# One ring of eight PSUM banks in place of four banks and a fixed group of four, with new merge and tail orders

## The diff under test

All eight banks become one tensor and one ring. A single result takes the next bank of the ring; a group of four heads takes the next aligned four (banks 0 to 3 or 4 to 7), and skips what lies before them. A group's four banks are freed two by two, by its two readers' counts. From the attention's last projection on, one aligned four is kept for the tail, and singles go round in the other four. The step orders of the merge and of the tail are both replaced; the steps themselves and their number (24 warm steps among them) stay.

```diff
 C_STEPS = [
     ("c_dt", 0), ("c_expert", 0), ("c_expert", 1), ("c_dt", 1), ("c_conv", 0), ("c_conv", 1), ("c_diag", 0),
-    ("c_conv_bc",), ("c_diag", 1), ("c_diag", 2), ("c_diag", 3), ("c_mix", 0), ("c_z",), ("c_decay", 0), ("c_mix", 1),
-    ("c_expert", 2), ("c_expert", 3), ("c_decay", 1), ("c_rows",), ("c_weight", 0), ("c_mix", 2), ("c_decay", 2),
-    ("c_mix", 3), ("c_weight", 1), ("c_weight", 2), ("c_expert", 4), ("c_expert", 5), ("c_decay", 3), ("c_weight", 3),
-    ("c_weight", 4), ("c_state", 0), ("c_y", 0), ("c_mix", 4), ("c_state", 1), ("c_expert", 6), ("c_state", 2),
-    ("c_weight", 5), ("c_weight", 6), ("c_state", 3), ("c_state", 4), ("c_expert", 7), ("c_state", 5), ("c_state", 6),
-    ("c_state", 7), ("c_squares", 0), ("c_weight", 7), ("c_out", 0), ("c_mix", 5), ("c_rstd", 0), ("c_y", 1),
-    ("c_squares", 1), ("c_mix", 6), ("c_mix", 7), ("c_gate",), ("c_out", 1), ("c_rstd", 1), ("c_end", 0),
-    ("c_end", 1),
+    ("c_diag", 1), ("c_diag", 2), ("c_diag", 3), ("c_conv_bc",), ("c_expert", 2), ("c_mix", 0), ("c_expert", 3),
+    ("c_decay", 0), ("c_mix", 1), ("c_z",), ("c_decay", 1), ("c_rows",), ("c_mix", 2), ("c_mix", 3), ("c_weight", 0),
+    ("c_expert", 4), ("c_decay", 2), ("c_weight", 1), ("c_expert", 5), ("c_expert", 6), ("c_state", 0),
+    ("c_weight", 2), ("c_state", 1), ("c_weight", 3), ("c_state", 2), ("c_mix", 4), ("c_weight", 4), ("c_y", 0),
+    ("c_state", 3), ("c_weight", 5), ("c_decay", 3), ("c_mix", 5), ("c_mix", 6), ("c_weight", 6), ("c_weight", 7),
+    ("c_expert", 7), ("c_state", 4), ("c_squares", 0), ("c_state", 5), ("c_mix", 7), ("c_state", 6), ("c_rstd", 0),
+    ("c_state", 7), ("c_y", 1), ("c_out", 0), ("c_gate",), ("c_squares", 1), ("c_out", 1), ("c_rstd", 1),
+    ("c_end", 0), ("c_end", 1),
 ]
...
 MERGE = (
-    "ww00waww1100a110a1a11a001www10w0ww1ww10ww0a10aw110a1aww011a01a010a11a01w10a10a101a001aw1001ww10a1a00"
-    "aw0010a1010a10a10a01010ac010101w"
+    "w0a0ww110wwa1w1a01a110a0011wwwa100ww1wwww010w101a01a0a101aa1010a11a01a01001a10a01a1001010w1w0ww10w10"
+    "1a010a10a0a01a0w1a0a10acww010101"
 )
...
-NBANK = 4
+NBANK = 8
...
-        quad = ctx.enter_context(nc.psum_tensor("quad", [128, HG * 512], F32))
-        WORK = [ctx.enter_context(nc.psum_tensor(f"bank{i}", [128, 512], F32)) for i in range(NBANK)]
-        MAXB = [quad[:, 0:512], quad[:, 512:1024]]
-        EXPB = [quad[:, 1024:1536], quad[:, 1536:2048]]
+        banks = ctx.enter_context(nc.psum_tensor("banks", [128, NBANK * 512], F32))
+        WORK = [banks[:, i * 512:i * 512 + 512] for i in range(NBANK)]
...
+        def next_turn():
+
+            at = turn[0]
+            while at % NBANK in kept:
+                at += 1
+            return at
...
         def bank_free(name):
-            n = work_place[name] = len(work_place)
-            return work_read[n % NBANK], n // NBANK
+
+            turn[0] = next_turn() + 1
+            bank = (turn[0] - 1) % NBANK
+            free = freed_by[bank]
+            work_place[name] = (bank, uses[bank])
+            uses[bank] += 1
+            freed_by[bank] = (work_read[bank], uses[bank])
+            return free
+
+        def quad_free(name, released):
+
+            at = -(-next_turn() // HG) * HG
+            turn[0] = at + HG
+            first = quad_place[name] = at % NBANK
+            free = freed_by[first:first + HG]
+            freed_by[first:first + HG] = released
+            return free
...
             def a_max(r):


                 bb, a = group(r)
-                quad_free(("a_max", r))
+                half = S["neg_max"]
+                for free in quad_free(("a_max", r), [(half, 2 * r + 1 + g // 2) for g in range(HG)]):
+                    pe.wait_ge(*free)
+                if r == 0:
+                    pe.wait_ge(S["a_k"], PLANES)
```

More of the change, by code:

```diff
@@ L137 @@
 A_STEPS += [("a_maxT", 1)] + [("a_exp", r) for r in range(PLANES, GROUPS + 2)] + [("a_out", 0), ("a_out", 1)]
-QUAD = [step for step in A_STEPS if step[0] == "a_max" or step[0] == "a_exp" and step[1] < GROUPS]
 C_STEPS = [
     ("c_dt", 0), ("c_expert", 0), ("c_expert", 1), ("c_dt", 1), ("c_conv", 0), ("c_conv", 1), ("c_diag", 0),
-    ("c_conv_bc",), ("c_diag", 1), ("c_diag", 2), ("c_diag", 3), ("c_mix", 0), ("c_z",), ("c_decay", 0), ("c_mix", 1),
-    ("c_expert", 2), ("c_expert", 3), ("c_decay", 1), ("c_rows",), ("c_weight", 0), ("c_mix", 2), ("c_decay", 2),
-    ("c_mix", 3), ("c_weight", 1), ("c_weight", 2), ("c_expert", 4), ("c_expert", 5), ("c_decay", 3), ("c_weight", 3),
-    ("c_weight", 4), ("c_state", 0), ("c_y", 0), ("c_mix", 4), ("c_state", 1), ("c_expert", 6), ("c_state", 2),
-    ("c_weight", 5), ("c_weight", 6), ("c_state", 3), ("c_state", 4), ("c_expert", 7), ("c_state", 5), ("c_state", 6),
-    ("c_state", 7), ("c_squares", 0), ("c_weight", 7), ("c_out", 0), ("c_mix", 5), ("c_rstd", 0), ("c_y", 1),
-    ("c_squares", 1), ("c_mix", 6), ("c_mix", 7), ("c_gate",), ("c_out", 1), ("c_rstd", 1), ("c_end", 0),
-    ("c_end", 1),
+    ("c_diag", 1), ("c_diag", 2), ("c_diag", 3), ("c_conv_bc",), ("c_expert", 2), ("c_mix", 0), ("c_expert", 3),
[6 more added lines that the diff above has]
+    ("c_end", 0), ("c_end", 1),
 ]
@@ L323, in build, with quad_kept, quad, kept_bank @@
         work_read = [sem(f"work_read{b}") for b in range(NBANK)]
-        work_place = {}
+        work_place, quad_place = {}, {}
+        turn, kept = [0], []
+        uses = [0] * NBANK
+        freed_by = [(work_read[i], 0) for i in range(NBANK)]
+        def next_turn():
[3 more added lines that the diff above has]
+            return at
         def next_bank():
-            n = len(work_place)
-            return WORK[n % NBANK], (work_read[n % NBANK], n // NBANK)
+            bank = next_turn() % NBANK
+            return WORK[bank], freed_by[bank]
         def bank_free(name):
-            n = work_place[name] = len(work_place)
-            return work_read[n % NBANK], n // NBANK
+            turn[0] = next_turn() + 1
[12 more added lines that the diff above has]
+            return free
+        def quad_kept(name):
+            free = quad_free(name, [None] * HG)
+            kept.extend(range(quad_place[name], quad_place[name] + HG))
+            return free
+        def quad(name):
+            return banks[:, quad_place[name] * 512:(quad_place[name] + HG) * 512]
+        def kept_bank(i):
+            return WORK[quad_place["kept"] + i]
         def bank_to_fill(name):
-            n = work_place[name]
-            return WORK[n % NBANK], work_filled[n % NBANK]
+            bank, _ = work_place[name]
+            return WORK[bank], work_filled[bank]
         def bank_filled(name):
-            n = work_place[name]
-            return work_filled[n % NBANK], n // NBANK + 1
+            bank, before = work_place[name]
+            return work_filled[bank], before + 1
         def bank_to_read(name):
-            n = work_place[name]
-            return WORK[n % NBANK], work_read[n % NBANK]
+            bank, _ = work_place[name]
+            return WORK[bank], work_read[bank]
         def run(steps):
@@ L389, in _, with warm @@
             h2 = hT[:, :, :].rearrange("p b t -> p (b t)")
-            def warm(n, operand):
+            def warm(n, operand, into):
                 for _ in range(n):
-                    mm(EXPB[0][:, :], operand[:, 0:128], operand, start=True, stop=True)
+                    mm(into[:, :], operand[:, 0:128], operand, start=True, stop=True)
             def first_x():
                 pe.wait_ge(consts, WARM_CONSTS)
-                warm(3, VA[:, :, :].rearrange("p t v -> p (t v)")[:, 0:TOK])
+                warm(3, VA[:, :, :].rearrange("p t v -> p (t v)")[:, 0:TOK], WORK[NBANK - 1])
                 pe.wait_ge(weights("ident"), 16)
@@ L598, in a_proj @@
                 mm(t[:, :], wt("wl"), xn[:, :], start=True, stop=True).then_inc(full, 1)
+                free = quad_free("a_q", [(S["a_q"], a + 1) for a in range(PLANES)])
                 for a in range(PLANES):
-                    mm(quad[:, a * 512:a * 512 + 512], wt("wq")[:, a * 128:a * 128 + 128], xn[:, :], start=True,
+                    pe.wait_ge(*free[a])
+                    mm(quad("a_q")[:, a * 512:a * 512 + 512], wt("wq")[:, a * 128:a * 128 + 128], xn[:, :], start=True,
                        stop=True).then_inc(S["a_q_filled"], 1)
@@ L605, in a_kv @@
                 pe.wait_ge(S["latent"], 1)
+                free = quad_free("a_k", [(S["a_k"], a + 1) for a in range(PLANES)])
                 for a in range(PLANES):
-                    pe.wait_ge(S["a_q"], a + 1)
+                    pe.wait_ge(*free[a])
                     rows = slice(64 * (a % 2), 64 * (a % 2) + 64)
-                    mm(quad[:, a * 512:a * 512 + 512], wt("wk")[rows, a * 128:a * 128 + 128], lat[rows, :],
+                    mm(quad("a_k")[:, a * 512:a * 512 + 512], wt("wk")[rows, a * 128:a * 128 + 128], lat[rows, :],
                        start=True, stop=True).then_inc(S["a_k_filled"], 1)
@@ L634, in a_max @@
```

(32 more changed lines are left out.)

## What the kernel has to compute

```python
# x: (2, 256, 128) on a core
xn = layernorm(x)
s  = global_attention(xn)     # 16 heads of 8; keys and values from a latent of 32
f  = xn
for l in range(2):            # local stream, depth 2
    q, k, v = split(shift_token(f) @ wqkv[l])      # 8 heads of 64, windows of 64 tokens
    f = f + local_attention(xpos(l2norm(q)), xpos(l2norm(k)), v) @ wo[l]
    h = layernorm(shift_token(f))
    a, g = split(h @ w1[l] + b1[l])
    f = f + (a * gelu(g)) @ w2[l] + b2[l]
x1 = x + s * silu(f)          # the two streams meet
n  = layernorm(x1)
m  = n + mamba2(n)            # conv of 4 taps, 4 heads of 64, state 128
e  = top2_of_8_experts(n)     # one gate per sequence, gelu(expert(n))
out = x1 + m * silu(e)
```

## Baseline

| what | value |
|---|---|
| time of the profiled execution | 215.0 us |
| span of its slowest core | 213.2 us |
| spans of all cores | 210.6 to 213.2 us |
| times of all runs | 239.87, 234.3, 215.0 us |
| TensorE (PE) busy | 190.7 us, 89% |
| VectorE (DVE) busy | 144.5 us, 68% |
| ScalarE (ACT) busy | 126.3 us, 59% |
| GpSimd (POOL) busy | 60.6 us, 28% |
| chain that ended last | PE 65%, DVE 20%, issue 7%, ACT 4%, POOL 2% |

### One profiled run, no edit

How to read it: one execution, slowest core, us unless ns; L and a number is a source line. 1 busy time by engine, 2 the same in 40 slices (tenths; PEclk the granted TensorE clock), 3 DMA queues, 4 the chain that set the end, 5 groups by cost and what they waited for, 6 DMA issues and landing times.

```text
span 213.2 us, 4135 instructions; the slowest of 8 cores (210.6 to 213.2 us)
## 1 busy us (share of the span) xinstructions
PE 190.7 (89%) x1392; PEld 120.2 (56%) x1392; DVE 144.5 (68%) x406; ACT 126.3 (59%) x292; POOL 60.6 (28%) x70
## 2 busy tenths in 40 slices
PE   6989999977999999999897996999996999998832
PEld 2675555655776757756545653766773544453421
DVE  2694988875757589879745566236566279899972
ACT  3246643798521965665697769641885384832681
POOL 2029240143310000442263103340000004577920
PEclk9999999999999999999999999799998899999995
DMA  5944289930000002023212000000000000000001
GB/s 122 308 180 185 78 188 317 331 82 0 3 3 5 0 0 76 26 103 105 89 58 51 0 3 0 3 2 3 0 2 0 0 0 0 0 5 0 0 2 49
DMA packets 5156, 12.66 MB, mean 59 GB/s; under 512 B 880, under 2 KB 1424, under 8 KB 4880
## 3 DMA queue, kind: packets, MB, share of 16 engines
q1 hardware_dynamic: 5136, 12.41, 18.9%
HBM read 6.87 MB, written 0.26 MB: 33 GB/s over the span
## 4 chain that ended last, share of the span: by engine, by line
PE 65%; DVE 20%; issue 7%; ACT 4%; POOL 2%; DVEq 0%; ACTq 0%; POOLq 0%
PE bank L493 5%; PE quad L394 4%; PE bank L413 4%; PE bank L478 4%; PE bank L672 3%; PE bank L771 3%; PE bank L510 3%; PE quad L635 3%; PE quad L657 3%; DVE MS L1282 3%; PE bank L435 3%; PE bank L580 3%; PE bank L553 3%; PE bank L525 3%; PE bank L436 2%
## 5 line engine op out<-in xcount | busy, mean ns | idle before, releaser
L1627 POOL TENSOR_TENSOR QK<-QK,swapped 128x512 f32<-128x512 f32 x16 | 20.2, 1271 | 57.6 <-DMA swapped<-sines 57.6
L1653 POOL TENSOR_TENSOR MS<-MS,frs 128x512 f32<-128x512 f32 x16 | 16.6, 1039 | 42.6 <-DVE frs L1292 42.6
L981 ACT ACTIVATE MS<-MS,fnm 128x128 f32<-128x128 f32 x64 | 24.8, 388 | 5.1 <-DVE fnm L1282 3.8
L1282 DVE CUSTOM_DVE_ANT_0 MS<-bank,W,qn 128x128 f32<-128x128 f32 x64 | 18.3, 347 | 8.4 <-PE bank L493 8.0
L1378 DVE TENSOR_REDUCE nmax<-quad 128x4 f32<-128x1024 f32 x16 | 18.8, 1220 | 1.6 <-PE quad L635 1.3
L943 ACT ACTIVATE squares<-bank 128x512 f32<-128x512 f32 x16 | 9.6, 597 | 15.9 <-DVE sines L1249 15.7
L1054 ACT ACTIVATE PT<-quad 128x1024 f32<-128x1024 f32 x16 | 15.5, 1018 | 3.1 <-PE quad L657 2.5
L510 PE MATMUL bank<-W,MS 128*128 128x128 f32 x64 | 11.2, 300 | 5.7 <-POOL MS L1653 5.7
L413 PE MATMUL bank<-W 128*128 128x256 f32 x48 | 13.4, 395 | 1.5 <-ACTq L946 0.7
L992 ACT ACTIVATE PP<-bank 128x512 f32<-128x512 f32 x16 | 9.5, 595 | 8.4 <-PE bank L510 8.4
L1248 DVE TENSOR_TENSOR QK<-bank,rope 128x512 f32<-128x512 f32 x16 | 11.0, 687 | 5.0 <-PE bank L436 4.3
(11 more groups left out here) (219 smaller groups left out, 428.5 us busy)
## 6 DMA issues: line engine op xcount, KB each, us to landing
swapped<-sines SPq DMA_DIRECT2D x32, 128.0 KB, 2.1
W<-w SPq DMA_DIRECT2D x1, 1562.0 KB, 17.5
W<-w SPq DMA_DIRECT2D x1, 1561.5 KB, 11.8
V<-V SPq DMA_DIRECT2D x8, 128.0 KB, 6.3
W<-w SPq DMA_DIRECT2D x1, 793.5 KB, 6.8
W<-w SPq DMA_DIRECT2D x1, 642.5 KB, 9.8
W<-w SPq DMA_DIRECT2D x1, 544.0 KB, 8.5
W<-w SPq DMA_DIRECT2D x2, 256.0 KB, 6.4
```

Source lines behind the costliest of these rows:

```text
L981: m = A(P, P, ACT.Exp, scale=-1.0, bias=pair_rows(fnm, b, s)[:, i:i + 1], accum_out=pair_rows(fsum, b, s)[:, i:i + 1])
L1282: dve.tensor_tensor_reduce(pair(MS, b, s)[:, c], t[:, a:a + 128], wt("band")[:, i % 2 * 128:i % 2 * 128 + 128], qn[:, 2 * b + i % 2, h:h + ...
L1627: gp.tensor_tensor(QK[:, p, :, tokens(b)], QK[:, p, :, tokens(b)], swapped[:, b, k % NSIN, :, :], ALU.add)\
L1653: gp.tensor_tensor(P, P, pair_rows(frs, b, s - 1).unsqueeze(2).to_broadcast([128, 4, 128]), ALU.mult)\
```

## Expected

TensorE was taken to bound the kernel up to about 165 us, VectorE the tail from 180 to 200. 2 us for ring and merge plus 2 us for the tail: 215.0 less 4 is 211.0 us, range 206.0 to 216.0.

## Measured

The kernel now needs 2.6% less time.

The whole change took 209.41 and 209.53 us, against 215.0 and 215.05 us before: a ratio of 0.9742, with a 95% interval of 0.97 to 0.9784.

The account below looks back on a forecast made before the run.

Parts of the forecast that it names:

- TensorE bounds the merged stage: Up to about 165 us: TensorE idle for only some 9 of the 140 us from 20 to 160.
- its largest wait is for GpSimd's rows: In the local attention, TensorE's largest wait, 5.7 us, is for normalised rows on GpSimd, not for a bank.
- the groups of the global attention: Matmuls of groups of four heads, running ahead, could be put where the local attention waits for GpSimd.
- The ring by itself can return no more than about 2 us: TensorE's waits plainly ended by a bank or the quad are 0.7, 0.6 and 0.3 us, so about 2 us at most.
- 2 us for the ring and the merge together: Up to about 165 us: fewer bank waits and an attention stream running ahead in the new merge save 2 us.
- the next group of four heads twice waited 2.4 us for VectorE: In the chain, the next group twice waited until VectorE had reduced the group before it, 2.4 us each.
- 2 us for the tail: In the tail, the new order of expert sums and the gate behind the last two saves 2 us; VectorE bounds there.
- The stretch from 160 to 180 us: VectorE is busy for only 12.7 us there; the change pulls expert sums into this idle stretch.
- The strongest rival: Groups wait for the slowest single in four aligned banks: 0.25 us for each of 19, some 5 us, 216; slower: 0.10.

Follow-up runs that it names:

- the mended order: The changed kernel, its ring kept, with five steps of the new merge moved ahead by one to four places: 223.25 to 224.26 us, ratio to before 1.0424.

## Afterwards

### Why the prediction was right or wrong

The measured gain is 5.5 us of 215.0 (5.6 in the span of the slowest core), and its main cause is the new merge, which needs the ring. With the ring alone and both old orders the kernel took 220.7 us, 5.7 more than before; with the new merge in the ring, and the old tail, it took 210.7, 10.0 less than that; the new tail makes it 209.4 and 209.5.

In the local attention the new merge issues one sequence's scores between the first and the second set of normalised rows that it collects of the other, so TensorE's waits for GpSimd fell from 5.7 to 2.7 us. At the end of the merged stage it puts two warm steps ahead of the wait for the sum of the two streams, which fell from 1.7 to 0.2 us, with 0.6 us of waiting now in front of the warm steps. With these long waits went the stretches at half clock that followed them. Part of this is lost again: TensorE now reaches a product of probabilities and values before a DMA copy of the values has landed, and waits for it for 1.5 to 2.7 us, the longest on the slowest core. Over the span TensorE is idle for 3.0 us less, and busy for 2.6 less with the same 1392 matmuls.

Only with more than four single banks can the order be so: in the old banks it asks nine times for a bank that only a later step frees. With five steps of the new merge moved ahead, to where four single banks suffice, the kernel took 223.4 us in the ring and 228.4 in the old banks.

The prediction had 215.0 less 4 is 211.0 us; the direction was right, and the parts were not.

- That TensorE bounds the merged stage, and that its largest wait is for GpSimd's rows, held. That wait shrank. What the merge put into its place are the other sequence's scores and warm steps, not the groups of the global attention that the prediction had in mind.
- "The ring by itself can return no more than about 2 us" failed. With the ring alone the kernel did not gain, but lost 5.7 us. The step behind it was to take the bank waits of the kernel before, 0.7, 0.6 and 0.3 us, as a measure of what another allocation could change. In the old order and the old banks they are small; in the ring the same order made groups of four heads wait 5.5 us for single results. That the old order had been fitted to its banks is the likely reason, but is not shown. The Trainium skill, page Perfetto Trace Analysis, section Matmul Optimizations, asks to make use of all eight PSUM banks for parallelism among instructions. Here that held only with an order that fits: with five steps of the new merge moved ahead eight banks in one ring were 5.0 us better than four and a fixed group, in the old orders 5.7 us worse.
- 2 us for the ring and the merge together is the term of the sum that was sized wrong: the merged stage ends 4.7 us earlier on the slowest cores (164.2 for 168.9 us), 2.3 of them idle time of TensorE and 2.4 busy time. The term left out the wait for the sum of the two streams, 1.7 us before, and the clock behind long waits, which it put at nothing. On the cores that kept full clock through the stage the gain is 4.6 us as well, 3.6 of them idle time, so the clock alone does not make up the difference. In the kernel before, the last 2.08 us wait for GpSimd ended at 132.7 us on the slowest core, and that for the sum of the streams at 161.9; they show what such a wait costs beyond itself (windows of the kernel before; the granted clock is the third number from the end):

```profile
130.00:132.00 2.00, 0.61 (x7) 0.37 (x4) 1.75 (x14) 1.88 (x5) 0.40 (x1) 1.00 0.00 0
132.00:134.00 2.00, 1.31 (x8) 0.98 (x10) 0.78 (x7) 1.31 (x7) 1.34 (x2) 0.72 0.00 0
134.00:136.00 2.00, 2.00 (x20) 1.55 (x18) 0.42 (x1) 1.88 (x10) 0.34 (x1) 0.50 0.00 0
136.00:138.00 2.00, 2.00 (x32) 1.70 (x32) 0.73 (x3) 1.14 (x3) 0.49 (x1) 0.93 0.03 8
...
164.00:166.00 2.00, 2.00 (x4) 1.24 (x5) 0.13 (x1) 1.86 (x4) 0.00 (x0) 0.50 0.00 0
```

  TensorE is full from 134 to 136 us, but does 20 matmuls there, against 32 in the next 2 us. The first stretch stands on six of the eight cores, the second on five. The changed kernel has a clock of 1.00 from 60 to 170 us on all eight. On four of them it pays one such stretch of its own, on the slowest behind the wait of 2.67 us at 46.5 us for the copy of the values; with four warm steps moved ahead of that wait, the clock stayed at 1.00 on all cores and the kernel took 206.6 and 208.4 us. The Trainium skill, page TensorE: Matmul & The Clock Gate, section HAM oscillation — how this bites in real kernels, describes a kernel that restarts at half clock after each of its waits, and advises to restructure so that TensorE stays busy. These traces agree for the waits above, with 0.50 behind them; behind other waits of 2 to 3 us the clock stayed at 1.00.
- That the next group of four heads twice waited 2.4 us for VectorE was misread. The 2.4 us are VectorE's work in the chain; TensorE did other matmuls meanwhile, and its waits for the maxima come to 0.3 us. In the new order a second group in flight does pay: with one group at a time the kernel took 212.7 us, 3.2 more, through a single wait of 2.25 us for ScalarE's exponentials and the slower matmuls behind it.
- 2 us for the tail was twice too much: it shrank from 44.4 to 43.4 us, and with the old tail order put back alone the kernel took 210.7 us, 1.2 more. The stretch from 160 to 180 us, in which VectorE was to have room, belongs to the merged stage up to 168.9 us; in the tail's own first 11.1 us VectorE was busy for 8.6 us before and is for 8.5 now, so nothing was pulled in there. TensorE's waits in the last output transposes fell from 3.5 to 1.3 us as the expert sums left the end, but VectorE, which does the same work, is still busy for 18.5 of the 20 us from 180 to 200, and TensorE's other waits in the tail grew: for the squares of the output from 1.7 to 2.1 us, for the states' weights from 0.9 to 1.3, and a new one of 0.8 us for the convolved rows.
- The strongest rival, that groups wait for the slowest single in their four banks, by some 5 us, is what the ring does with the old orders (5.7 us). It did not decide, since the new merge leaves no such wait.
- The whole sum and its range start from one execution of 215.0 us; the other two on record then were 239.87 and 234.3 us. The median over all executions of the changed kernel, 218.14 us, lies above the range of 206 to 216; the 209.4 and 209.5 us that the comparison rests on lie in it.

Not shown: how much a merge order made anew for the old banks would give; the moved steps are a repair, not the best order for them. The new orders as they are were not tried in the old banks, where they would not go on. Nor was it tried to issue the copies of the values so that they land before their product.

### What to carry to other kernels

An order of work can be fitted to the buffers it was made for: small waits for buffers do not say that other buffers would do nothing, and a new allocation is to be judged with an order made for it, and each also alone. To see what an order needs, list the requests for a buffer that come before the step that frees it. A wait of TensorE is priced with the clock that may fall behind it: count its busy time for the same number of matmuls in both profiles, on several cores, and put filler work ahead of a long wait, not behind it. Where the profile names no releaser of a wait, look in the program for what it waits on there, and in the trace for when that landed.

### What the runs showed of the hardware

That so much would hang on single waits was not expected. TensorE's granted clock fell to 0.50, the lower of its two levels (1.2 of 2.4 GHz), behind single idle times of 1.73 and 2.08 us (the kernel before), 2.54 (the mended order), 2.25 (one group at a time) and 2.67 us (the changed kernel), and stayed there for some microseconds although TensorE was then full; behind the waits of 1.2 us for GpSimd in the kernel before it was 1.00.

The length of the wait alone does not decide whether it falls. Before the change all eight cores waited 2.08 us near 131 us; six fell, and cores 1 and 2 kept 1.00. In the changed kernel the copy of the values brought the clock down on the four cores that waited 2.07 to 2.67 us for it, and not on the four that waited 1.47 to 2.13. With one group at a time two cores waited 3.0 us for it and kept 1.00. Before the change the merged stage ended at 166.3 us on core 1, which kept 1.00 throughout, and at 168.9 on core 7, where it fell twice.

The copies by DMA were slow while weights were loaded. In the changed kernel the copies of the values (128 KB each) that were issued from 30 to 36 us, with the DMA engines' busy share at 0.96 or more until 46 us, took 12.1 to 17.8 us to land on the slowest core; those issued from 99 to 113 us took 2.3 to 3.7.
